# Moving the logits, exponentials and values of a head pair two fills nearer to its row maxima

### What is the reference?

```python
std_logits = jnp.einsum('bhid,bhjd->bhij', q, k) * dh ** (-0.5)
p1 = (x @ W1p).reshape(B, T, H, 4)
p2 = (x @ W2p).reshape(B, T, H, 4)
lines_h = jnp.transpose(plucker_lines(p1, p2), (0, 2, 1, 3))
Jlines = lines_h @ _J6.T
plucker_bias = jnp.einsum('bhic,bhjc->bhij', lines_h, Jlines)
logits = std_logits + plucker_bias * plucker_scale[None, :, None, None]
causal = jnp.triu(jnp.ones((T, T), bool), 1)
logits = jnp.where(causal[None, None], -jnp.inf, logits)
attn = jax.nn.softmax(logits, axis=-1)
out = jnp.einsum('bhij,bhjd->bhid', attn, v)
out = jnp.transpose(out, (0, 2, 1, 3)).reshape(B, T, D)
return out @ Wout + bout
```

### Which lines change?

Every entry of LOGITS and of VALUES comes two fills earlier. The three parts of a pair's logits are issued after fills 1, 3 and 5 of step p + 2, where they were issued after fills 3 and 5 of that step and fill 1 of the next. The four tiles of the values of group g start at fill 2 of step 2g + 4, where they started at fill 4. Part 2 of pair 5, which was issued behind the loop, now falls in its last fill, so it is taken out of the two lists behind the loop. Nothing that is computed changes, and neither do the fills, the maxima and their DMAs.

```diff
         TILES = (0, 1, 3, 2)
-        LOGITS = {divmod(FILLS * (p + 2) + 3 + 2 * g, FILLS): (p, g) for p in range(NP) for g in range(3)}
-        VALUES = {divmod(FILLS * (2 * g + 4) + 4 + 2 * i, FILLS): (g, jt)
+        LOGITS = {divmod(FILLS * (p + 2) + 1 + 2 * g, FILLS): (p, g) for p in range(NP) for g in range(3)}
+        VALUES = {divmod(FILLS * (2 * g + 4) + 2 + 2 * i, FILLS): (g, jt)
                   for g in range(NG - 1) for i, jt in enumerate(TILES)}
...
-            for p, g in [(NP - 3, 2), *((p, g) for p in (NP - 2, NP - 1) for g in range(3))]:
+            for p, g in [*((p, g) for p in (NP - 2, NP - 1) for g in range(3))]:
                 exponential(p, g)
...
-            logits(NP - 3, 2)
             maxima(NP - 1, next_fill()).then_inc(m_full, 1)
             values(NG - 2, TILES[0])
             logits(NP - 2, 0)
```

### Where does the old version spend its time?

The page is one execution under the profiler, slowest core; times in us unless marked ns, Lnnn a source line. Parts: engine busy times, 40 slices in busy tenths (PEclk is TensorE's granted clock), DMA queues, the critical chain, the costliest instruction groups (busy, mean ns, idle before and its releaser), DMA issues.

```text
span 237.5 us, 3493 instructions; the slowest of 8 cores (234.3 to 237.5 us)
## 1 busy us (share of the span) xinstructions
PE 222.8 (94%) x1124; PEld 156.5 (66%) x1124; DVE 178.1 (75%) x464; ACT 129.6 (55%) x231; POOL 113.6 (48%) x126
## 2 busy tenths in 40 slices
PE   7499999999999869899999999999999999999994
PEld 2176888788788544766665544455678888888871
DVE  4457778988988967796699982383677898878664
ACT  2356574677476140464567868303657567766540
POOL 3105686889877420021013435200467587777650
PEclk9979999999999958999999999999999999999999
DMA  4995049963431300000000000000004980000001
GB/s 115 285 276 155 11 78 221 323 150 91 132 96 40 129 0 4 0 0 1 3 3 1 4 1 4 0 0 3 0 1 145 250 224 6 0 1 0 3 0 44
DMA packets 16386, 16.63 MB, mean 70 GB/s; under 512 B 1904, under 2 KB 10736, under 8 KB 16368
## 3 DMA queue, kind: packets, MB, share of 16 engines
q1 hardware_dynamic: 16096, 16.27, 25.2%
q10 hardware_dynamic: 272, 0.13, 0.2%
HBM read 16.07 MB, written 0.29 MB: 69 GB/s over the span
## 4 chain that ended last, share of the span: by engine, by line
PE 60%; DVE 20%; ACT 6%; issue 6%; DMA 3%; POOL 2%; SPq 1%; DVEq 0%; ACTq 0%
PE psum L994 13%; PE psum L995 13%; PE psum L996 12%; DVE shared L727 6%; PE psum L1161 5%; PE psum L1076 4%; PE psum L1202 4%; ACT shared L523 4%; PE psum L1131 3%; DMA w_raw<-in_L_ffn_w_down 3%; DVE w_lo L779 2%; PE psum L1179 2%; POOL qt L423 2%; DVE qt L735 2%; DVE xn L933 1%
## 5 line engine op out<-in xcount | busy, mean ns | idle before, releaser
L423 POOL TENSOR_TENSOR qt<-shared,qt 128x512 fp32r<-128x512 f32 x62 | 89.4, 1443 | 58.8 <-DVE qt L735 33.0
L727 DVE TENSOR_TENSOR shared<-psum,shared 128x512 f32<-128x512 f32 x62 | 42.6, 688 | 22.8 <-ACT shared L523 22.1
L530 ACT CAST qt<-shared 128x512 fp32r<-128x512 f32 x46 | 28.6, 621 | 42.2 <-DVE shared L727 42.2
L994 PE MATMUL psum<-xt_hi,w_hi 128*128 128x512 f32 x128 | 51.1, 399 | 0.0
L995 PE MATMUL psum<-xt_lo,w_hi 128*128 128x512 f32 x128 | 51.0, 398 | 0.0
L996 PE MATMUL psum<-xt_hi,w_lo 128*128 128x512 f32 x128 | 50.6, 395 | 0.0
L523 ACT ACTIVATE shared<-psum 128x512 f32<-128x512 f32 x62 | 36.8, 596 | 6.1 <-PE psum L996 5.2
L779 DVE TENSOR_TENSOR w_lo<-w_raw,w_hi 128x512 fp32r<-128x512 f32 x39 | 32.4, 832 | 0.0
L994 PE MATMUL psum<-qt,w_hi 128*128 128x512 f32 (+1 forms) x66 | 27.0, 409 | 4.1 <-POOL qt L423 4.0
L1076 PE MATMUL psum<-idle 128*128 128x512 bf16 x102 | 27.6, 418 | 1.2 <-DVE idle L845 1.2
L994 PEld LDWEIGHTS psum<-xt_hi,w_hi 128*128 128x128 f32 x128 | 24.3, 190 | 6.1 <-DVE shared L727 0.3
(11 more groups left out here) (161 smaller groups left out, 278.9 us busy)
## 6 DMA issues: line engine op xcount, KB each, us to landing
shared<-cw_dram SPq DMA_DIRECT2D x16, 256.0 KB, 6.7
w_raw<-in_L_ffn_w_gate SPq DMA_DIRECT2D x14, 256.0 KB, 3.8
w_raw<-in_L_ffn_w_up SPq DMA_DIRECT2D x14, 256.0 KB, 4.3
w_raw<-in_L_ffn_w_down SPq DMA_DIRECT2D x14, 256.0 KB, 5.3
qt<-mt SPq DMA_DIRECT2D x16, 2.0 KB
out<-x_sb SPq DMA_DIRECT2D x4, 64.0 KB, 1.6
shared<-in_L_attn_Wqkv SPq DMA_DIRECT2D x1, 192.0 KB, 4.3
bias<-in_L_attn_bqkv SPq DMA_DIRECT2D x1, 192.0 KB, 4.5
```

What stands on the lines that cost most here:

```text
L423: nc.gpsimd.tensor_tensor(h_lo[:, f, :], h_buf[:, f % 2, :], h_hi[:, f, :].bitcast(F32), ALU.subtract).then_inc(lo_done, 1)
L530: nc.scalar.copy(h_hi[:, f, :], h_buf[:, f % 2, :]).then_inc(hi_done, 1)
L727: nc.vector.tensor_tensor(h_buf[:, f % 2, :], U[buffer(n, f)], s_buf[:, f % 2, :], ALU.mult).then_inc(h_done, 1)
L994: nc.tensor.matmul(o, a_hi, b_hi, start=start, stop=False)
```

### How long did it take before?

| | us |
|---|---|
| time, median of 3 runs | 238.98 (238.95 to 240.51) |
| profiled execution, its time | 239.38 |
| its span on the slowest core | 237.5 |
| its spans on the other cores | 234.3 to 237.0 |
| PE busy, whole span | 222.8 (94%) |
| DVE busy, whole span | 178.1 (75%) |
| ACT busy, whole span | 129.6 (55%) |
| POOL busy, whole span | 113.6 (48%) |

### What did the forecast say?

The prediction took the loop to be bound by TensorE and VectorE together. It summed 238.98 + 1.2 (waits) - 0.2 (shorter tail) = 240.0 us, between 238.4 and 242.2 us 8 times in 10.

### Faster or slower?

Run time went up by 2.5%.

The changed kernel takes 244.72 us (median of 4 runs, 244.03 to 246.30) where the kernel before takes 238.96 us in the same runs: 1.0248 times as long, 95% interval 1.0215 to 1.0281. It is slower, and the predicted 240.0 us with its upper bound of 242.2 us was too fast.

What follows compares the result with a forecast made beforehand.

Steps and rivals of the forecast that it cites:

- The landing of the DMAs: In the loop, for pair 4: the maxima's DMAs land 2.2 us behind VectorE's copy, 2.54 us at most.
- The three waits: Loop steps 3, 4 and 6: TensorE stops 0.6 to 0.9 us, costing about 0.4 us each, 1.2 us together.
- The values behind a stop: In the loop: VectorE runs dry 0.1 to 0.5 us; a tile of values right behind adds an unstated amount.
- The end behind the loop: Behind the loop: one exponential and two small products leave, but ScalarE idles 0.72 us; 0.2 us given back.
- The rival that earlier places cost by themselves: In the loop: values waiting for exponentials and masks, and products crowding TensorE in other fills, cause the loss; no chance given.

### Why was the prediction wrong?

The main cause of the measured 1.0248: TensorE now reaches the logits of several pairs before the DMAs with these pairs' row maxima have landed, and waits; in three of the loop's steps (3, 4 and 6) that starves VectorE, and on five of eight cores in the profiled execution it was followed by half the TensorE clock. With the wait taken away and everything else left as in the change the kernel took 239.24 us, 0.9997 times the kernel before (0.9964 to 1.0030). With the wait left in and TensorE kept busy by idle products at the two longest stops it took 241.97 us, 1.0107 times (1.0074 to 1.0140). So the waits, with the idle products in them, are worth some 1.1% and the fallen clock some 1.4%. Two steps of the prediction failed: its sum had no term for the clock, and it put the tiles of values behind a stop at nothing. The loop below is the time from the first to the last issue of the maxima's DMAs.

**The landing of the DMAs: right.** The prediction estimated 2.2 us from the end of VectorE's copy to the landing, from the 0.57 us between the two issues and the 1.6 us of another small DMA. Measured where the logits waited for it: 2.26 to 2.31 us in steps 3, 4 and 6, and 2.45 to 2.48 us in step 2, where the wait lengthened nothing.

**The three waits: right, in number and in cost.** The prediction had TensorE stop in steps 3, 4 and 6, for 0.6 to 0.9 us each, at a cost of 0.4 us each or 1.2 us in all. In the profile of the change TensorE is shown idle for 0.48 to 0.52 us in step 4 and 0.63 to 0.66 us in step 6. In step 3 it is hardly shown idle, but the logits start 2.26 to 2.30 us behind the copy there, and 1.61 or 1.62 us without the wait. From one copy of the maxima to the next, the three stretches that hang on a landing grew by 0.45, 0.33 and 0.45 us on core 1, 1.2 us together.

**The values behind a stop: put at nothing.** The prediction said that a tile of values right behind a stop adds to the loss, but its sum had nothing for it. On core 1, which kept its clock, the two stretches with such tiles, those that end in steps 5 and 7, grew by 0.49 and 0.46 us, and so the loop by 2.1 us, from 26.1 to 28.3. The first tile occupies TensorE for 1.0 us just when its lead over VectorE has been used up. In step 4 VectorE waited 0.60 and 0.39 us behind the two tiles; with the wait for the DMAs taken away it waited 0.33 and 0.39 us there, and in the kernel before 0.25 and 0.27 us in this step. With the logits moved and the values left at their old places the loop was 27.3 to 27.4 us where the clock held: about 1.2 us for the waits by themselves. The new places by themselves cost 0.2 to 0.3 us; the remaining 0.6 us appears only with both.

**The clock: missing, and the larger part of the miss.** No term of the sum and no bound of the range had it, and by the two ratios above it is worth some 3.4 us, give or take 1, of the 4.7 us between 240.0 and 244.72. On core 2, after a microsecond in which TensorE was busy for 0.52 us, the granted clock was 0.50 to 0.54 from 129 to 132 us, which is the lower of its two levels, 1.2 GHz for 2.4; eight products of values took 1.82 us there for 1.06 us at full clock. One such fall lengthened the loop by 1.5 to 1.7 us (29.8 to 30.0 us against 28.3), two by 3.2 us (31.5 us). The kernel's time is that of the slowest of eight cores, so it was enough that some cores had two. With idle products in the wait all eight cores kept 1.00 through the loop. The Trainium skill, "TensorE: Matmul & The Clock Gate", section "Part 1: The HAM clock gate", says that TensorE's clock is gated to one of two levels by how busy the engine has lately been. By that rule the trace agrees: 1.00 and 0.50 in the rows, and no fall where the engine was kept busy. The same stops were not followed by a fall on three cores; what decides it is not shown by these runs. The kernel before had such falls ahead of the loop: on core 0, after TensorE had been busy for 0.26, 0.56, 0.39 and 0.00 us of the four microseconds from 81 us on, the granted clock was 0.50 from 85 to 90 us. Six of its eight cores fell there, and they entered the loop at 116.2 to 117.6 us, the other two at 114.3 or 114.4. These stops were longer, but a stop's price in clock, and its chance from core to core, stood in a trace that the prediction had.

**The end behind the loop: a small miss.** The prediction gave back 0.2 us for the exponential and the two products that moved into the loop. From the last issue of the maxima's DMAs to the addition into the residual core 1 took 12.7 us before (142.9 to 155.6) and 12.7 us after (145.4 to 158.1). ScalarE only waits longer there for pair 6's logits, 1.88 us instead of 0.71:

```profile
145.93 2.43 ACT L611 ACTIVATE shared<-psum 128x1024 f32<-128x1024 f32 x3 [1.88 <-PE psum L1179]
```

**The rival that earlier places cost by themselves: not the main cause here, but not empty.** Without the wait the new places cost 0.2 to 0.3 us of loop. Yet with logits and values one fill earlier instead of two, where no DMA is waited for, the loop took 27.5 us at full clock and the kernel 240.65 us, 1.0048 times (1.0020 to 1.0076), while it was expected to be within 0.6 us of the loop before: there a tile of values falls behind a short fill, and VectorE waits 0.51 us for the next one. That explains a part of the 1.3 us; the cause of the rest stays open.

### What carries over to other kernels?

A wait on the engine that paces a loop is not paid by its own length: add what that engine does next before it feeds the others again, here tiles of values that brought the loop's loss from 1.2 to 2.1 us. And a busy share can hide a wait: in step 3 it was found in the chain of work and in the time from copy to logits, which was the same 2.3 us as where TensorE was shown idle. Where TensorE has run without a gap, count any new stop of half a microsecond as a risk to its clock, read the granted clock core by core, and price it by the slowest core. If a wait cannot be avoided, idle products in it are cheap: here they brought 1.0248 down to 1.0107, though leaving the work where the data had already landed is better still.

### What was not expected of the hardware?

A stop of about half a microsecond, in a loop of 28.3 us in which TensorE was busy for 25.57 us (core 1), was followed by more than three microseconds at half clock, on some cores and not on others. Of the 16 stops of this length in the changed kernel's profile (steps 4 and 6 on eight cores), seven were followed by a fall: two of the eight of 0.48 to 0.52 us in step 4 (cores 2 and 6), and five of the eight of 0.63 to 0.66 us in step 6 (cores 0, 2, 4, 5 and 6). The length of the stop alone does not decide it: with the values left at their old places the stops were as long, and only two of 16 were followed by a fall, both in step 4.
